# Window mask of a six-layer local attention: added by VectorE instead of by a TensorE product

## The edit

The bf16 copies of mask and identity go, and with them the mask product at the head of each unit; each of the 32 score products now starts its own piece of the bank. VectorE first adds the float32 mask to the scores, out of PSUM into SBUF; maximum and subtraction then read and write SBUF. What waited for the bank's reader to end (the subtraction) now waits for the addition. The table of beats is new in all its entries, so the order of steps on every engine changes in places.

```diff
 WINDOW_BEATS = {
-    "period": 53.78, "lag": 19.52, ... "max": 1.95, "exp": 2.99, "sum": 3.64, "norm": 5.61, "p_turn": 5.98, ...
-    ... "y1": -8.38, ... "table": 2.33, "move": -26.19,
+    "period": 54.25, "lag": 19.23, ... "max": 1.5, "exp": 3.3, "sum": 2.92, "norm": 8.38, "p_turn": 6.19, ...
+    ... "y1": 4.14, ... "table": 4.1, "move": -9.93,
 }
...
-    def masks(self, e, g):
+    def arrived(self, e):
         e.wait_ge(self.loaded, 32)
-        e.tensor_copy(self.ident16[:, :], g.ident[:, :])
-        e.tensor_copy(self.wmask16[:, :, :, :], self.wmask[:, :, :].unsqueeze(2).to_broadcast([128, CH, 4, 128]))
...
             def attend(self, e, l, u):
-                e.wait_ge(*(self.v_copied.of(l, 3), self.less.of(l, 0), self.hatted.of(l, 6), self.hatted.of(l, 7))[u])
-                e.matmul(bank[:, :], ident16[:, :], wmask16[:, t, :, :].rearrange("p h k -> p (h k)"), start=True, stop=False)
+                e.wait_ge(*(self.v_copied.of(l, 3), self.masked.of(l, 0), self.hatted.of(l, 6), self.hatted.of(l, 7))[u])
                 for y in range(4):
...
                             m = e.matmul(bank[o:o + 32, c0:c0 + 64], self.qt[r, u % 2, y, 32 * a:32 * a + 32],
-                                         self.kt[r, hp, 128 * t + 32 * a:128 * t + 32 * a + 64], start=False, stop=y == 3 and a >= 2)
+                                         self.kt[r, hp, 128 * t + 32 * a:128 * t + 32 * a + 64], start=True, stop=True)
...
-                e.wait_ge(*(self.less.of(l, 1), self.o_copied.of(l, 0), self.turned.of(l, 7), self.p_copied.of(l, 2))[u])
+                e.wait_ge(*(self.masked.of(l, 1), self.o_copied.of(l, 0), self.turned.of(l, 7), self.p_copied.of(l, 2))[u])
...
                     if t == 0:
-                        e.wait_ge(*self.less.of(l, 2))
+                        e.wait_ge(*self.masked.of(l, 2))
...
             def unit_on_vector(self, e, l, u):
                 e.wait_ge(*self.score.of(l, u))
-                e.tensor_reduce(mx, sc, AX.X, ALU.max).then_inc(self.max.sem, 1)
-                e.wait_ge(*self.max.of(l, u))
                 if u >= 2:
                     e.wait_ge(*self.p_turn.of(l, u - 2))
-                e.tensor_tensor(pr, sc, bc(mx, 64), ALU.subtract).then_inc(self.less.sem, 1)
+                e.tensor_tensor(pr.rearrange("p (y a) k -> p y (a k)", y=4), bank[:, :].rearrange("p (y k) -> p y k", y=4),
+                                wmask[:, u // 2:u // 2 + 1, :].to_broadcast([128, 4, 128]), ALU.add).then_inc(self.masked.sem, 1)
+                e.wait_ge(*self.masked.of(l, u))
+                e.tensor_reduce(mx, pr, AX.X, ALU.max).then_inc(self.max.sem, 1)
+                e.wait_ge(*self.max.of(l, u))
+                e.tensor_tensor(pr, pr, bc(mx, 64), ALU.subtract).then_inc(self.less.sem, 1)
```

More of the change, by code:

```diff
@@ L602, in _ @@
             by_beat(s.on_gpsimd(e) for s in streams)
-            g.window_state.masks(e, g)
+            g.window_state.arrived(e)
             g.window_state.clear_others(e)
@@ L623 @@
 WINDOW_BEATS = {
[L624 to L628, removed]
+    "period": 54.25, "lag": 19.23, "part": 2.49, "qk": 4.39, "square": 1.58, "ss": 0.85, "rnorm": 3.11, "hat": 2.88, "cos": 4.8,
+    "sin": 8.3, "rot": 6.6, "turn": 7.18, "turned": 9.27, "values": 2.4, "next_values": 2.41, "v_copy": 2.06, "unit0": 12.09,
+    "unit1": 16.91, "unit2": 21.42, "unit3": 26.4, "max": 1.5, "exp": 3.3, "sum": 2.92, "norm": 8.38, "p_turn": 6.19, "p_copy": 7.8,
+    "av": 8.69, "o_copy": 10.29, "out0": 32.83, "out1": 37.85, "ffn": 39.85, "centre": 1.82, "y1": 4.14, "ln_square": 3.45, "var": 3.51,
+    "rstd": 6.36, "ln_norm": 5.93, "up": 7.73, "gelu": 9.52, "gated": 9.11, "down": 10.17, "y2": 13.55, "table": 4.1, "move": -9.93,
 }
@@ L658, in __init__ @@
         self.base, self.wmask = sb("base", [128, 4, CH, DH]), sb("wmask", [128, CH, 128])
-        self.wmask16, self.ident16 = sb("wmask16", [128, CH, 4, 128], BF16), sb("ident16", [128, 128], BF16)
         self.qt, self.kt = ([sb(f"{n}_{z}", s) for z in range(SEQ)] for n, s in (("qt", [128, 2, HP // 2, 128]), ("kt", [128, HP, WIN + T])))
@@ L696, in windowed_block @@
         state = g.window_state
-        base, wmask16, ident16, tab = state.base, state.wmask16, state.ident16, sb("tab", [128, 2, 4, CH, DH])
+        base, wmask, tab = state.base, state.wmask, sb("tab", [128, 2, 4, CH, DH])
         table, summed = Done(sem("table")), Done(sem("summed"))
@@ L731, in __init__ @@
                 self.values, self.v_copied, self.v_moved = done("values", 4), done("v_copied", 4), done("v_moved", 32)
+                self.masked = done("masked", UNITS)
                 self.score, self.max, self.less, self.exp = done("score", UNITS), done("max", UNITS), done("less", UNITS), done("exp", UNITS)
@@ L957, in unit_on_vector @@
                 bank = self.B[(3, 3, 0, 1)[u]]
-                sc = bank[:, :].rearrange("p (h k) -> p h k", h=8)
                 pr, mx, den = self.pr[:, u % 2, :, :], self.mx[:, u % 2, :], self.den[:, u % 2, :]
```

## The program it belongs to

```python
# local_attention(q, k, v): 16 heads of 64, windows of 32 queries,
# each window sees its own 32 keys and the 32 before them
bk2, bv2 = look(bk), look(bv)                       # (b, h, nw, 64, 64)
mask = (it < jb) | (it > jb + w) | (jb == -1)
sim = jnp.einsum('bhwie,bhwje->bhwij', bq, bk2) * QK_SCALE
sim = jnp.where(mask, -jnp.finfo(sim.dtype).max, sim)
attn = jax.nn.softmax(sim, -1)
out = jnp.einsum('bhwij,bhwje->bhwie', attn, bv2)

def attn_layer(x, Wqkv, qs, ksc, Wo):               # qkv, l2norm, rotary, then:
    out = local_attention(q, k, v)
    return out.transpose(0, 2, 1, 3).reshape(b, n, INNER) @ Wo

for i in range(DEPTH):                              # DEPTH = 6
    x = attn_layer(shift_tokens(x), Wqkv[i], ...) + x
    x = ffn_layer(shift_tokens(x), ln_g[i], ..., W2[i], b2[i]) + x
```

## Where the time went without the edit

| | |
|---|---|
| time, median of 3 runs | 829.42 us (828.31 to 832.7) |
| time of the profiled execution | 828.67 us |
| its span on the slowest core | 826.9 us (cores: 820.8 to 826.9) |
| PE busy | 713.2 us, 86% |
| DVE busy | 584.8 us, 71% |
| ACT busy | 521.9 us, 63% |
| POOL busy | 388.7 us, 47% |
| granted TensorE clock of the cores | 0.906 to 0.914 |

### One profiled run, no edit

How to read it: one execution, slowest core, us unless ns; L and a number is a source line. 1 busy time by engine, 2 the same in 40 slices (tenths; PEclk the granted TensorE clock), 3 DMA queues, 4 the chain that set the end, 5 groups by cost and what they waited for, 6 DMA issues and landing times. The chain is left out here.

```text
span 826.9 us, 19641 instructions; the slowest of 8 cores (820.8 to 826.9 us)
## 1 busy us (share of the span) xinstructions
PE 713.2 (86%) x7717; PEld 495.8 (60%) x7765; DVE 584.8 (71%) x1174; ACT 521.9 (63%) x1167; POOL 388.7 (47%) x515
## 2 busy tenths in 40 slices
PE   6878989898989989998999898678899778999973
PEld 4754676567657756775676567456766563444761
DVE  3659987997799599868987897236499377666055
ACT  3325867777677777776777687358387385545632
POOL 2607754675567376635855574069430295111000
PEclk9798999999999999999999999777998695666996
DMA  7302010123105110601050110030200104000000
GB/s 228 134 19 62 2 48 1 46 69 115 36 12 135 48 46 2 182 2 46 24 160 1 46 48 2 5 98 2 84 1 2 36 19 103 1 1 1 7 2 13
DMA packets 16716, 38.98 MB, mean 47 GB/s; under 512 B 5992, under 2 KB 10344, under 8 KB 14448
## 3 DMA queue, kind: packets, MB, share of 16 engines
q1 hardware_dynamic: 16624, 37.72, 16.4%
HBM read 24.21 MB, written 0.26 MB: 30 GB/s over the span
## 5 line engine op out<-in xcount | busy, mean ns | idle before, releaser
L1015 POOL TENSOR_TENSOR wb_work<-wb_work,wb_tab 128x256 f32<-128x256 f32 x192 | 158.5, 850 | 53.9 <-DVE wb_work L941 53.3
L762 PE MATMUL bank<-wb_w_qkv,wb_ysh 128*128 128x512 f32 x192 | 103.9, 624 | 5.2 <-DVE wb_ysh L1085 3.6
L1020 POOL TENSOR_TENSOR wb_work<-wb_work 128x512 f32<-128x512 f32 x48 | 63.3, 1319 | 74.4 <-DVE wb_work L949 73.5
L861 ACT ACTIVATE wb_work<-bank 128x512 f32<-128x512 f32 x96 | 56.9, 592 | 56.3 <-PE bank L762 55.6
L949 DVE TENSOR_TENSOR wb_work<-wb_work,wb_tab 128x512 f32<-128x512 f32 x96 | 82.1, 855 | 0.2
L768 PEld LDWEIGHTS bank<-ident,wb_work 128*128 128x128 f32 x384 | 44.6, 140 | 50.6 <-DVE wb_work L954 26.6
L1026 POOL TENSOR_TENSOR wb_pr<-wb_pr,wb_den 128x512 f32<-128x512 f32 x48 | 50.0, 1042 | 51.1 <-DVE wb_den L971 51.1
L935 DVE TENSOR_REDUCE wb_ss<-wb_work 128x8 f32<-128x512 f32 x96 | 65.2, 679 | 11.8 <-ACT wb_work L861 11.7
L941 DVE SCALAR_TENSOR_TENSOR wb_work<-wb_rn,bank 128x512 f32<-128x512 f32 x96 | 65.1, 679 | 10.3 <-ACT wb_rn L867 8.3
L796 PE MATMUL bank<-wb_kt,wb_qt 64*32 64x64 f32 x3072 | 55.1, 223 | 16.5 <-issue 6.4
L768 PE MATMUL bank<-ident,wb_work 128*128 128x128 f32 x384 | 59.8, 278 | 9.2 <-DVE wb_work L954 9.2
(11 more groups left out here) (456 smaller groups left out, 1707.4 us busy)
## 6 DMA issues: line engine op xcount, KB each, us to landing
wb_w_qkv<-in_L_ffn_Wqkv SPq DMA_DIRECT2D x6, 1536.0 KB, 10.1
wb_vs<-wb_v SPq DMA_DIRECT2D x12, 768.0 KB, 5.3
wb_w_o<-in_wb_wo SPq DMA_DIRECT2D x6, 512.0 KB, 10.5
sk_operands<-sk_PQ SPq DMA_DIRECT2D x4, 512.0 KB, 7.4
wb_w<-in_L_ffn_W SPq DMA_DIRECT2D x6, 341.0 KB, 10.6
wb_vs<-wb_v SPq DMA_DIRECT2D x12, 128.0 KB, 5.7
wb_w<-in_wb_w SPq DMA_DIRECT2D x6, 192.0 KB, 10.0
wb_scales<-in_wb_scales SPq DMA_DIRECT2D x6, 128.0 KB, 5.6
```

The lines of the kernel that those rows point to most:

```text
L762: e.matmul(self.B[n % 2][:, :], self.ysh[:, 128 * t:128 * t + 128], w.w_qkv[:, l % 2, f:f + 512], start=True, stop=True).then_inc(self.qk. ...
L861: e.activation(self.sq[:, n % 2, :], self.B[n % 2][:, :], ACT.Square).then_inc(self.squared.sem, 1)
L1015: a = e.tensor_tensor(rb[:, :, o:o + 32], hat[:, :, s:s + 32], tab[:, l % 2, 2 * j + 1, t:t + 1, o:o + 32].to_broadcast([128, 8, 32]), ALU ...
L1020: e.tensor_tensor(ra, ra, rb, ALU.add).then_inc(self.rotated[0].sem, 1)
```

## Forecast, written ahead of the run

Neither TensorE nor VectorE was taken as the bound alone; counting each engine's work by half, 33/2 less 16/2 gave about 8 us more, the new order nothing: 837 us, with 817 to 856 us for 8 times in 10.

## On the chip

New time over old: 1.0142, so slower.

The changed kernel takes 841.66 us (median; 840.54 lowest) beside 828.98 us before. The ratio is 1.0142, 95% interval 1.0107 to 1.0177: about 12 us slower. The ratio compares fast executions alone; one of the four of the changed kernel was slow (882.99 us) and stands in its median. Now the page of the kernel after, from its parts 1 and 5 (line engine op out<-in xcount | busy, mean ns | idle before).

A forecast was written before the change was run, and what follows sets the result against it.

The forecast's parts named there:

- Slower, 837 us, 817 to 856: Whole kernel: 837 us predicted, 817 to 856 us for 8 times in 10; slower by over 0.5% had chance 0.56.
- the move forecast, 8 us: Whole kernel: half of 33 us added on VectorE less half of 16 us removed from TensorE, about 8 us more.
- Neither engine is the bound alone, so each term counts by half: Six layers: TensorE (91% busy) and VectorE (83%) mostly wait for each other, so 33/2 less 16/2 us.
- 16 us by the estimate: Mask products on TensorE: each holds it 0.33 us, 48 units make 16 us.
- the extreme case, up to the full 33 us: VectorE alone sets the pace, its idle share staying at 17%: up to the full 33 us come, 862 us.
- VectorE takes over TensorE's place, 91% busy beside 87%: In 180 us at unchanged length, VectorE rises from 149 to 163 us (91%), TensorE falls from 163 to 156 (87%).
- The order adds nothing: New order of steps: can't be priced from the profile, so taken as adding nothing, with the range widened.
- The added pass costs 0.69 us and the others keep their time: VectorE: addition out of PSUM priced like the subtraction, 0.69 us; maximum and subtraction stay at 0.69 us from SBUF.
- a chain longer by 0.36 us: Each unit's own chain: grows by the 0.69 us pass less the 0.33 us mask product, 0.36 us.
- The score bank comes free one pass earlier and helps: Score bank: free after one VectorE pass instead of two, 0.7 us earlier, helping the next product in that bank.

## Review

### Why the prediction was right, and where its sum was not

The main cause: the mask's addition gives VectorE 48 more passes of 0.68 us, 33 us, on an engine that works in order and on which TensorE waits; taken from TensorE are 48 mask products. In the six layers TensorE does 8.9 us less and is idle 20.4 us more, and they take 11.5 us longer. How much of this is the work and how much the new order of steps has no single answer. Written as steps that the runs measured, first in the order of steps of the kernel before, the old order: leaving the mask product out brought 829.7 us to 821.3 (ratio 0.9903), the addition in the old order then brought it to 856.0 (1.0314), and the new order gave back 1.72% of it (1.0142). In shares of the time before, -0.97, +4.11 and -1.72 make the measured +1.42%, or in us -8, +34 and -14 make +12. With the new order first, the same four corners read +13 us for the order (843.3 us), -8 for the product (835.5) and +7 for the addition (841.7). Both ways are measured; the addition's price is 34 us in one order and 7 in the other.

*Slower, 837 us, 817 to 856.* Measured 841.7. Direction and range hold, and the move forecast, 8 us, is two thirds of the 12 measured. Its terms hold less well than their sum.

*Neither engine is the bound alone, so each term counts by half.* Near the truth for TensorE: its mask products hold it for 16 us by the estimate, and leaving them out gained 8, in the old order (0.97%, give or take 0.3) and in the new (0.98%, give or take 0.5). But the busy time that was read for TensorE before, 163.1 of 180 us, lacks the mask products, whose matmuls aren't in that core's trace (6120 matmuls in the block beside 6168 weight loads). It could not fall from 163 to 156 us by leaving them out, and it didn't: it was 162.7 after. Where they are recorded, they lengthen TensorE's busy time by 12.6 us in all. Wrong for VectorE in the old order, and this is the step that failed: the addition was taken at 16.5 us and cost 34. There the extreme case, up to the full 33 us, was what came: the block without mask had 85.3 us of VectorE idle time, with the addition 82.2. (That case was given as the idle share staying at 17%, which would make 33/0.83, 40 us; the 33 us are the idle time staying.) In the new order the step missed to the other side, 7 us. At equal granted clock the two prices are 29 and 4 us.

*VectorE takes over TensorE's place, 91% busy beside 87%.* It doesn't: over the same 180 us VectorE is busy 85% and TensorE 90% in the changed kernel. The work that was added went into length.

*The order adds nothing.* Wrong by 13 to 14 us either way, and its sign hangs on the work. With the addition the new order gains 14 us; with the mask product still on TensorE it costs 13 (843.3 us), without any mask 13 too (835.5 us). The two errors, the addition 17 us too cheap and the order 14 us too dear, nearly cancel. That the total was close is luck.

*The added pass costs 0.69 us and the others keep their time.* The addition took 0.68, and in the changed kernel the subtraction, now out of SBUF, still 0.69. But that hangs on the order: in the old order the same subtraction took 39.8 us for its 48, mean 830 ns against 692. Twenty of the 48 took 0.77 to 1.24 us, and each of them ran beside a multiplication on GpSimd for 0.22 us or more; in the changed kernel none overlapped one by more than 0.11 us. The Trainium skill's "SBUF — State Buffer", in the section "Who interferes with whom", says that a VectorE instruction with two inputs in SBUF contends with a GpSimd instruction that reads SBUF. The trace agrees with those twenty. The addition, which reads one of its inputs from PSUM, kept 0.67 to 0.69 us beside the same GpSimd work. How much of the time those 6.6 us are worth was not tried.

*Why is a pass of 0.69 us so dear in the old order?* It acts in two ways, and a run tells them apart in part. Without any mask, an extra pass of the same length that nothing reads, put behind the subtraction, cost 20 us (821.3 to 841.3). That is mainly occupancy: everything behind it on VectorE comes later, and TensorE's matmuls waited 19.8 us for the rotary sums of other parts in place of 10.6 without the pass (27.8 with the addition). The other 14 us of the 34 are left for where the addition stands, ahead of maximum, subtraction and exponential, for the slower subtraction and for the clock; none was tried by itself. A unit took 6.37 us from its first VectorE pass to its multiplied weights, with the extra pass 6.13, without either 5.65; so the extra pass delays the unit too, and 20 us is no pure price of occupancy. How the 14 divide is open.

*What did the new order do?* It puts one VectorE step fewer between subtraction and sum: two in 31 of the 48 units, where the old order has three in 26 of them. The unit with its addition is back at 5.66 us, what it had before (5.68), and VectorE's idle time falls to 75.5 us. (A unit's time is counted from its first VectorE pass, so the mask product isn't in it; a chain longer by 0.36 us was forecast.) In the same order without the addition VectorE reaches the sum too early: the block holds 45.6 us of waits for the exponential with the mask product in place, 40.5 without any mask, and 9.9 with the addition. The passes between subtraction and sum are the same in all three. What differs is the exponential: it starts 1.41 us after the subtraction ends with the mask product, 1.25 without mask, and 0.52 with the addition, because ScalarE is still at steps that stand ahead of it. In 42 of the 48 units these include the copies of transposed weights, with the addition in 19.

The order costs 13 us without the addition, and the trace shows where TensorE stands idle for it. With the mask product, its transposes of the weights waited 20.3 us in place of 3.0 for the subtraction that frees their bank, and the projections of queries and keys 13.0 us in place of 0.2 for a VectorE pass; other waits fell, and in all it was idle 48.2 us in the block in place of 37.4. Without any mask the same two waits were 21.1 and 13.0 us. Which entries of the table of beats make them was not tried. The one test took the visible wait instead: with the mask product in the new order and the sum put one step later, the waits for the exponential fell to 3.0 us, the transposes' wait grew to 26.8, the unit from 5.60 to 6.53 us, the idle time came back at other steps, and the kernel took 853.5 us against 843.3.

*The score bank comes free one pass earlier and helps.* Not isolated, but the traces point that way: in the new order the transposes that wait for this bank waited 20.3 us for the subtraction with the mask product, and 12.3 us for the addition in the changed kernel.

### What to carry to other kernels

Where two in-order engines hand work to each other at 80 to 90% busy, a pass has no price of its own: here the same 33 us of VectorE passes cost 34 us in one order of steps and 7 in another, while the mask products that left TensorE were worth 8 us in both. For a first forecast allow for about the whole busy time of what is added, and say which order it is for. An order belongs to its work: the same table was worth 14 us with the addition and cost 13 without, so judge work and order together, and measure both crossings before blaming either. And a wait seen in the profile isn't a price: taking 43 us of waits away made the kernel 10 us slower. Follow a wait back through the other engines first; this one began two engines earlier, at a bank that came free late. Last, compare the counts of matmuls and weight loads before reading a busy time: 48 matmuls were missing from one core's record.

### What the runs showed of the hardware

A VectorE subtraction of 128x512 with both inputs in SBUF took 0.77 to 1.24 us in place of 0.69 when it ran beside a GpSimd multiplication for 0.22 us or more (20 of 48 in the old order), and 0.69 where they overlapped by 0.14 us or less; an addition with one input in PSUM kept a mean of 0.68 to 0.69 us in both orders, and so did the extra reduction over one tile in SBUF (0.67 to 0.68). The granted clock inside the block, a mean of stretches at its upper level of 2.4 GHz and a few at the lower one, was 0.98 before, 0.97 after and 0.96 with the addition in the old order, and 0.98 without any mask in the old order. The same 6120 matmuls kept TensorE busy 424.9 us in this last kernel and 434.6 us with the addition in the old order. The lower clock went with TensorE's longer waits, and on cores of equal clock the addition still cost 29 us. The mask product, a bf16 matmul of 128x128 by 512 columns, took a median of 0.39 us in the trace, of which 0.26 us on average (12.6 us for 48) lengthened TensorE's busy time.
